# Half of the K projection moved into the V stage, with its weights loaded as float32 and converted on VectorE

## What was changed

The eight 128-row pieces of `wk` are no longer converted by the load. They are loaded as float32 on SyncE's queue, behind the x tiles there, into the memory that `kf` later takes, and VectorE converts them to `wk_bf` in eight copies, four in tile 8 and four in tile 9 of the first stage. K for the first half of the tokens (`th` 0) is computed in groups of 16 matmuls: one behind the V matmuls in each of tiles 9 to 15, the eighth behind the last V matmuls. All of these use PSUM columns 1024 to 2047, and each is copied out by ScalarE right behind it in the program. The second half (`th` 1) stays in a stage of its own, with two PSUM buffers.

```diff
-    for i in range(16):
-        srcw, dst, c2, sem = (wvT_h, wv_bf, i, "dV%d" % i) if i < 8 \
-            else (wkT_h, wk_bf, i - 8, "dWK")
-        def fdma(e, srcw=srcw, dst=dst, c2=c2):
-            return e.dma_start(out=dst[:, c2, :], in_=srcw[c2 * 128:(c2 + 1) * 128, :])
-        sch.op("gpsimd", fdma, inc=sem, n=16)
-    m["wk_all"] = ("dWK", sch.cnt["dWK"])
+    for c2 in range(8):
+        def fdma(e, c2=c2):
+            return e.dma_start(out=wv_bf[:, c2, :], in_=wvT_h[c2 * 128:(c2 + 1) * 128, :])
+        sch.op("gpsimd", fdma, inc="dV%d" % c2, n=16)
+    for c2 in range(8):
+        def fkdma(e, c2=c2):
+            return e.dma_start(out=kf[:, c2, :].bitcast(F32),
+                               in_=wkT_h[c2 * 128:(c2 + 1) * 128, :])
+        sch.op("sync", fkdma, inc="dKa", n=16)
+    m["wkf_all"] = ("dKa", sch.cnt["dKa"])
+
+    def emit_wkconv(c2):
+        def fcv(e, c2=c2):
+            return e.tensor_copy(out=wk_bf[:, c2, :], in_=kf[:, c2, :].bitcast(F32))
+        m["wkc", c2] = sch.op("vector", fcv, waits=[m["wkf_all"]] if c2 == 0 else [],
+                              inc="cV")
+
+    def emit_k_group(j, th, po, w0):
+        for c in range(NCH):
+            for kbb in range(2):
+                def fk(e, j=j, th=th, c=c, kbb=kbb, po=po):
+                    return e.matmul(PS[:, po + kbb * 512: po + kbb * 512 + 512],
+                                    wk_bf[:, c, j * 128:(j + 1) * 128],
+                                    xl_fm[:, c, th * 1024 + kbb * 512: th * 1024 + kbb * 512 + 512],
+                                    start=(c == 0), stop=(c == NCH - 1))
+                w = w0 if (c == 0 and kbb == 0) else []
+                last = (c == NCH - 1 and kbb == 1)
+                r = sch.op("tensor", fk, waits=w, inc="cP" if last else None)
+                if last:
+                    m["kmm", th, j] = r
+        def fke(e, j=j, th=th, po=po):
+            return e.copy(out=kf[:, j, th * 1024:(th + 1) * 1024], in_=PS[:, po:po + 1024])
+        w = [("cP", m["kmm", th, j])]
+        if th == 0 and j == 0:
+            w.append(("cV", m["wkc", 7]))
+        m["ke", th, j] = sch.op("scalar", fke, waits=w, inc="cA")
...
             emit_v(q - 1)
         if q >= 2:
             emit_ve(q - 2)
+        if q in (8, 9):
+            for k2 in range(4):
+                emit_wkconv(4 * (q - 8) + k2)
+        if q >= 9:
+            j = q - 9
+            w0 = W(("cA", m["lnTe", 7]) if j == 0 else None,
+                   ("cV", m["wkc", 7]) if j == 0 else None,
+                   ("cA", m.get(("ke", 0, j - 1))) if j >= 1 else None)
+            emit_k_group(j, 0, 1024, w0)
     emit_v(NT - 1)
     emit_ve(NT - 2)
+    emit_k_group(7, 0, 1024, [("cA", m["ke", 0, 6])])
     emit_ve(NT - 1)
...
     for j in range(NCH):
...
+        po = (j % 2) * 1024
+        w0 = W(("cA", m["lnTe", NT - 1]) if j == 0 else None,
+               ("cA", m["ke", 0, 7]) if j == 1 else None,
+               ("cA", m.get(("ke", 1, j - 2))) if j >= 2 else None)
+        emit_k_group(j, 1, po, w0)
+    m["ke_all"] = m["ke", 1, 7]
```

More of the change, by code:

```diff
@@ L93, in build_nc @@
     PSb = PS.bitcast(BF16)
-    sem_names = (["dX", "dX2", "dT0", "dT1", "dT2", "dT3", "dWK",
+    sem_names = (["dX", "dX2", "dT0", "dT1", "dT2", "dT3", "dKa",
                   "dAB0", "dB0", "dB1", "dB2", "dB3", "dWB0", "dWB1", "dY",
@@ L226, in build_nc @@
             emit_ve(q - 2)
+        if q in (8, 9):
[7 more added lines that the diff above has]
+            emit_k_group(j, 0, 1024, w0)
     emit_v(NT - 1)
     emit_ve(NT - 2)
+    emit_k_group(7, 0, 1024, [("cA", m["ke", 0, 6])])
     emit_ve(NT - 1)
     m["ve_all"] = m["ve", NT - 1]
-    ii = 0
     for j in range(NCH):
[L234 to L256, removed]
+        po = (j % 2) * 1024
[4 more added lines that the diff above has]
+    m["ke_all"] = m["ke", 1, 7]
     def emit_xl2(q):
```

## The computation

```python
def attn(x, W):                       # x: layernorm of the input, [2048, 1024] on a core
    kv = x @ W.T
    K, V = kv[..., :d], kv[..., d:]
    scores = einsum('bqd,bkd->bqk', x, K) + causal_mask
    return x + einsum('bqk,bkd->bqd', softmax(scores), V)

def ffn(x, rail_maker, rail_up_proj, w_cproj):
    y = einsum('btri,hrij->bthrj', x.reshape(b, t, 64, 16), rail_maker)
    z = einsum('bthrj,hrkj->bthrk', y, rail_up_proj)
    return gelu(z.reshape(b, t, -1)) @ w_cproj.T

x = x + attn(layernorm(x), W)
x = x + ffn(layernorm(x), rail_maker, rail_up_proj, w_cproj)
```

## Baseline

| | |
|---|---|
| time, median of 3 runs | 1391.26 us (1391.0 to 1391.43) |
| the profiled execution: time, span of the slowest core | 1392.15 us, 1390.6 us |
| spans of the 8 cores | 1385.9 to 1390.6 us |
| PE, DVE, ACT, POOL busy | 92%, 55%, 31%, 9% |
| granted clock, mean of the cores | 0.980 to 0.989 |
| V matmuls (line 150) | 62.7 us busy, idle before them 18.4 us, 18.1 us of it for `wv_bf` |
| K matmuls (line 239) | 55.2 us busy, idle before them 0.3 us |
| feed-forward matmuls (line 451) | 957.7 us busy |

### One profiled run, no edit

The page is one execution under the profiler, slowest core; times in us unless marked ns, Lnnn a source line. Parts: engine busy times, 40 slices in busy tenths (PEclk is TensorE's granted clock), DMA queues, the critical chain, the costliest instruction groups (busy, mean ns, idle before and its releaser), DMA issues.

```text
span 1390.6 us, 17012 instructions; the slowest of 8 cores (1385.9 to 1390.6 us)
## 1 busy us (share of the span) xinstructions
PE 1283.4 (92%) x6015; PEld 586.4 (42%) x6136; DVE 771.2 (55%) x771; ACT 435.7 (31%) x840; POOL 126.7 (9%) x208
## 2 busy tenths in 40 slices
PE   1789978887589999999999999999999999999998
PEld 0344434332344444444444444444444444444443
DVE  1351065432456666666666666666666666666666
ACT  2462333332333333333333333333333333333330
POOL 3120020000610010000000010000000100000000
PEclk9999999998799999999999999999999999999999
DMA  9500012000721112211111123211111122111115
GB/s 252 111 2 0 0 18 44 1 1 1 111 41 31 31 31 44 48 31 31 31 31 31 31 37 52 34 31 31 31 31 31 31 46 45 31 31 31 31 31 242
DMA packets 28304, 60.87 MB, mean 44 GB/s; under 512 B 3136, under 2 KB 3136, under 8 KB 28224
## 3 DMA queue, kind: packets, MB, share of 16 engines
q0 software_dynamic: 23616, 43.00, 19.2%
q1 hardware_dynamic: 3456, 12.58, 2.5%
q10 hardware_dynamic: 1152, 4.19, 0.9%
HBM read 94.37 MB, written 8.39 MB: 74 GB/s over the span
## 4 chain that ended last, share of the span: by engine, by line
PE 88%; DMA 4%; DVE 3%; issue 2%; ACT 2%; POOL 1%; DVEq 0%; ACTq 0%; POOLq 0%
PE PS L451 63%; PE PS L422 8%; PE PS L293 5%; PE PS L239 4%; PE PS L355 3%; DMA wv_bf<-wvT 3%; PE PS L150 2%; DMA ab_b2b<-abp 1%; DVE x_t L316 1%; ACT xlroll L201 1%; PE PS L271 1%; PE PS L531 1%; PE PS L498 1%; DVE vt L168 0%; DVE bnst L323 0%
## 5 line engine op out<-in xcount | busy, mean ns | idle before, releaser
L468 DVE TENSOR_TENSOR x_t<-PS,x_t 128x1024 f32<-128x1024 f32 x512 | 627.1, 1225 | 367.5 <-PE PS L451 351.8
L451 PE MATMUL PS<-wbuf,h_a 128*128 128x512 bf16 x2007 | 480.0, 379 | 2.2
L451 PE MATMUL PS<-wbuf,h_b 128*128 128x512 bf16 x2008 | 477.6, 379 | 2.1
L451 PEld LDWEIGHTS PS<-wbuf,h_b 128*128 128x128 bf16 x2048 | 200.4, 98 | 241.6
L451 PEld LDWEIGHTS PS<-wbuf,h_a 128*128 128x128 bf16 x2048 | 200.4, 98 | 241.5
L438 ACT ACTIVATE h_b<-PS 128x512 bf16<-128x512 f32 x256 | 152.8, 597 | 344.4 <-PE PS L422 337.7
L438 ACT ACTIVATE h_a<-PS 128x512 bf16<-128x512 f32 x256 | 152.0, 597 | 329.7 <-PE PS L422 320.9
L422 PE MATMUL PS<-xl_fm,kf 128*128 128x512 bf16 x501 | 190.4, 382 | 8.6 <-DVE xl_fm L542 4.3
L406 POOL DMA_DIRECT2D wbuf<-wcT x128 | 67.9, 548 | 880.0 <-PE PS L422 876.6
L293 PE MATMUL PS<-vt,PT_s 128*128 128x512 bf16 x264 | 77.4, 397 | 26.5 <-ACT PT_s L283 17.7
L150 PE MATMUL PS<-wv_bf,xl_fm 128*128 128x512 bf16 x249 | 62.7, 399 | 18.4 <-DMA wv_bf<-wvT 18.1
(11 more groups left out here) (66 smaller groups left out, 396.4 us busy)
## 6 DMA issues: line engine op xcount, KB each, us to landing
wbuf<-wcT POOLq DMA_DIRECT2D x128, 256.0 KB, 6.7
y<-x_t SPq DMA_DIRECT2D x16, 512.0 KB, 2.7
x_t<-x ACTq DMA_DIRECT2D x8, 512.0 KB, 21.4
x_t<-x SPq DMA_DIRECT2D x8, 512.0 KB, 20.7
wv_bf<-wvT POOLq DMA_DIRECT2D x8, 256.0 KB, 26.5
wk_bf<-wkT POOLq DMA_DIRECT2D x8, 256.0 KB, 41.0
ab_b<-abp POOLq DMA_DIRECT2D x8, 256.0 KB, 7.9
ab_b2b<-abp POOLq DMA_DIRECT2D x8, 256.0 KB, 8.2
```

The costliest lines, as they stand in the source:

```text
L451: return e.matmul(PS[:, p * 1024 + eh * 512: p * 1024 + eh * 512 + 512], h_sl[c % 2][:, zi, tt * 128:(tt + 1) * 128], wbuf[:, (c % 2) * 4 ...
L468: return e.tensor_tensor(out=x_t[:, tt, :], in0=PS[:, p * 1024:p * 1024 + 1024], in1=x_t[:, tt, :], op=ALU.add)
```

## A guess before measuring

TensorE was taken as nearly the bound in the V stage. Pauses +17 us (21 less 4 of idle time), conversions +2.5 and load +2 were summed as +21 us: 1411 us expected, between 1401 and 1419 us.

## Measured

The kernel now needs 2.7% more time.

| | before | after |
|---|---|---|
| median | 1391.61 us, 8 runs | 1429.03 us, 8 runs |
| ratio, 95% interval | | 1.0271 (1.0259 to 1.0282) |
| span of the profiled execution, slowest core | 1390.6 us | 1424.9 us |
| spans of the 8 cores | 1385.9 to 1390.6 us | 1412.6 to 1424.9 us |
| granted clock, mean of the cores | 0.980 to 0.989 | 0.966 to 0.985 |

The change costs 37.4 us.

The account below looks back on a forecast made before the run.

Parts of the forecast that it names:

- The pauses: V stage, after the K groups of tiles 9 to 14: TensorE waits 3.5 us six times, 21 us, net +17 us.
- 4 us of idle time that was there: TensorE's idle time from tile 10 to the end of the V stage, about 4 us, all the change can win.
- The clock behind the pauses: V stage, matmuls behind the new pauses: the prediction has no term for a lower clock there.
- The conversions: VectorE, four ahead of tile 9's statistics: 2.5 to 4.9 us of work assumed, +2.5 us.
- the four ahead of tile 10: VectorE, second four conversions: they hide behind a K group.
- The load: Start of the program: wk follows x on its queue at once and shares the end of wv's load, +2 us.
- Giving back: Early last stage: pauses keep the clock full, up to 17 us back, 1389 or 1387 us; any faster result 0.06.

## Review

### Why the prediction was wrong

**The main cause of the 37.4 us** is ScalarE's copy of each new K group out of PSUM, issued ahead of the next tile's normalisation. It makes TensorE wait 3.5 us in each of six tiles, and behind most of these waits the granted clock falls and the next matmuls run slow. Moved behind the next tile's normalising pass, with everything else of the change kept, the kernel took 1394.2 us instead of 1429.0 us: 34.8 us for the place of that copy.

**The pauses: right.** The prediction read them off ScalarE's queue as 3.5 us, six times, less 4 us of idle time that was there, +17 us. The trace after shows 3.46 to 3.67 us six times. To see what the waits cost without a fall of the clock, 14 matmuls that nothing uses were put into each of the six, and the kernel took 1416.1 us. It lies 21.9 us above the one with the copy moved, which has no such waits (1394.2 us); less the 5.4 us that moving the K groups alone gains, that is +16.5 us.

**The clock behind the pauses: the step that failed.** The prediction let all matmuls behind a pause run at the full clock, and thought of the clock only as something that pauses might give back. On the slowest core tiles 9 to 14, each behind a pause, took 12.71, 10.98, 12.65, 13.62, 13.62 and 13.64 us; the one of 10.98 us stayed at full clock. The other five lost 11.3 us against it, and tile 15 lost 2.7 us more, 14.0 us in all: 12.3 us behind the six waits for the copy, and 1.7 us in tile 9, behind the wait that the conversions make. That the tiles were slow because TensorE had stood idle was shown by filling the six waits with matmuls that nothing uses: 13.0 us came back (1429.0 to 1416.1 us) with more work done. A denser mix of V and K as the cause is ruled out by the same run and by the kernel with the copy moved, where V and K alternate without a pause at full clock.

The level can be read: at a granted clock of 1.00, the 2.4 GHz level, the sixteen matmuls of a V group take 3.46 us from the start of the group to the start of what follows, 0.216 us each. In the slow groups the granted clock stood at 0.50, the 1.2 GHz level, with four matmuls in 1 us instead of six; a group of 5.9 us has its greater part at that level and its end at full clock, and eight transposes take 1.01 us instead of 0.61 us. The Trainium skill, in "TensorE: Matmul & The Clock Gate", section "HAM oscillation — how this bites in real kernels", describes a loop whose every round begins at the lower clock because of the wait before it; by that rule the tiles here would each begin slow. The trace agrees for tiles 12 to 15 on this core, whose transposes already took 1.01 us. In tiles 9 and 11 the transposes still ran at full speed (0.61 us) and the clock fell only in the V group behind them (0.89 from 85 to 86 us, 0.50 from 87 to 88 us), and tile 10, behind a wait of 3.51 us, stayed at 1.00.

The trace of before already held a sign of the price. Its timeline of TensorE, start of the V stage and of attention, and the busy times of the stretch of attention (columns: stretch, length, PE, PEld, DVE, ACT, POOL, granted clock, DMA share, GB/s):

```profile
44.76 1.06 PE L211 MATMUL PS<-eye,xlroll 128*128 128x128 bf16 x8
45.61 4.74 PE L150 MATMUL PS<-wv_bf,xl_fm 128*128 128x512 bf16 x15
...
180.74 1.65 PE L293 MATMUL PS<-vt,PT_s 128*128 128x512 bf16 x4 [2.65 <-ACT PT_s L283]
...
180.00:190.00 10.00, 7.95 (x38) 3.80 (x39) 5.68 (x11) 3.35 (x14) 2.39 (x2) 0.83 0.01 2
```

Behind the waits for `wv` the transposes took 1.06 and the V group 4.74 us, together 1.5 us more than at full speed (the granted clock of that stretch reads 1.00 all the same, so only the durations show it). Behind a wait of 2.65 us four matmuls took 1.65 us, with a granted clock of 0.83 in the stretch from 180 to 190 us. Waits of 1.0 to 1.1 us in the V stage were followed by groups of 3.62 us. So a pause three times as long as the present ones had a price in this trace: six times 1.5 us is 9 us, as an estimate from the first of these rows. It would still have been too low, and it was not sure, as a wait of that length is not always followed by slow matmuls: in the kernel with the copy moved the same four of attention, behind the same wait of 2.65 us, took 1.02 us.

**The conversions: about right in size, incomplete in effect.** +2.5 us was forecast for the four that stand on VectorE ahead of tile 9's statistics. They took 3.33 us of VectorE, tile 9 waited 3.47 us, and its transposes began 7.31 us behind tile 8's, where before it was 4.37 us: +2.9 us. But this wait, too, cost the clock: 1.7 us in the changed kernel, 2.9 us where the load and the conversions ran alone. That the four ahead of tile 10 are hidden was right.

**The load: right in kind, 1 us short.** +2 us was forecast because `wk` shares the end of `wv`'s load. The last `wv` piece was used 2.4 us later (46.33 against 43.95 us), and tile 8's transposes began 3.1 us later (77.69 against 74.63 us); the 0.7 us between the two were not traced. In all four kernels with the new load the last piece came at 45.7 to 46.9 us, in the two without it at 42.7 and 43.95 us. Load and conversions alone, on the kernel before, took 1399.2 us, 7.7 us more: 4.5 us were forecast, and the slow group explains 2.9 us of the difference.

**Giving back: not seen.** The counter-case was that pauses let the clock stay full early in the last stage, for up to 17 us. (It was put at 1389 us or less; +17 us for the pauses less 17 us, with the load and the conversions at nothing, is 1391 us.) The 0.8 and 0.7 slices stayed. From the start of attention to the end the changed kernel took 1216.7 us (208.19 to 1424.9), the one with the copy moved and no such pauses 1216.9 us (174.98 to 1391.9); so nothing came back through the pauses.

**The sum**, on the slowest core up to the start of attention (171.35 us before, 208.19 us after, +36.8 us):

| term | forecast | measured |
|---|---|---|
| six pauses | +21 | +21.8 (six times 10.98 - 7.35 us; 7.35 us is a tile without a pause) |
| idle time filled by the K groups | -4 | -5.0 |
| slow matmuls in tiles 9 to 15 | 0 | +14.0 |
| load, up to tile 8 | +2 | +3.1 |
| conversions, tile 8 to tile 9 | +2.5 | +2.9 |
| sum | +21.5 | +36.8 |

The prediction wrote its sum as 21 us and its time as 1411 us, 19.7 us above the 1391.3 us that it started from; the terms themselves give 21.5 us. Behind the start of attention this core took 2.5 us less than before (1216.7 against 1219.3 us), but two other cores of the kernel before took 1216.2 and 1217.6 us there, so that is no gain of the change. The measured 1429.0 us lies 10 us above the upper end of the range, 1419 us; without the 14.0 us of slow matmuls it would have been 1415 us (an estimate), inside it. The term that the sum put at nothing is what made it wrong.

### What to carry to other kernels

When work is interleaved into another loop, place its copy-out in the queue of the engine that does it by when the next tile's critical chain must start, not beside the matmuls that it belongs to: here one copy of 1.01 us per tile, moved by a few positions, decided between 1429 and 1394 us. Price a new pause of TensorE twice, as the wait and as the slow matmuls behind it, and take the second price from rows of the same trace where matmuls follow a wait of that length; as it is not paid behind every such wait (here behind five of six on one core, three of six on another), give it as a range from nothing to the dearest row. Judge the parts of a change apart: here moving the K groups gained 5.4 us, and the load and conversions that came with it lost 7.7 us.

### What else the runs showed of the hardware

- The same pauses cost cores differently. In the changed kernel tile 10, behind a wait of 3.51 or 3.52 us, ran at full speed on all eight cores, and tiles 9 and 11 were slow on all eight; from tile 12 on the cores part. Core 7 had waits of 3.46 to 3.51 us in tiles 10 to 15, core 0 of 3.46 to 3.67 us, but on core 7 only every second V group was slow, at 5.30 us:

```profile
107.60 5.30 PE L179 MATMUL PS<-wv_bf,xl_fm 128*128 128x512 bf16 x16
...
119.82 0.61 PE L240 MATMUL PS<-eye,xlroll 128*128 128x128 bf16 x8 [3.46 <-ACT xlroll L230]
120.26 3.62 PE L179 MATMUL PS<-wv_bf,xl_fm 128*128 128x512 bf16 x16
```

  Its granted clock from 90 to 170 us was 0.94, against 0.87 on two and 0.81 on five of the other cores, and its span 1412.6 us was the shortest of the eight. What sets which pause is followed by a slow group was not tried and stays open.
- A conversion of 128x1024 from float32 in SBUF to bf16 in SBUF took 0.62 us on VectorE (four in 2.49 us); the cast of the same size out of PSUM took 1.23 us. The Trainium skill, in "VectorE: DVE Perf Modes", section "What auto-detection actually checks", has a double rate for an instruction whose single source and whose destination both lie in SBUF, with outer dimensions that are even or equal (here 1024); the trace agrees, at half the time of the cast out of PSUM.
- GpSimd's pass over a tile (128x1024 float32) took 1.20 us as a rule, but 2.69 us beside the first four conversions and 1.93 us beside the second, and the first four conversions took 3.33 us. With the load and the conversions alone, GpSimd's pass (75.75 to 76.95 us) had nearly ended when the first four began (76.60 us): it took 1.20 us and they took 2.69 us. So the two were slow where they ran at the same time; on this kernel's path only VectorE's share of it counted. What they contend for was not tried.
